# Moving z's turn, q and k's projection, the token units and one expert load inside a software-pipelined transformer cycle

**Profiler page.** The page is one execution under the profiler, slowest core; times in us unless marked ns, Lnnn a source line. Parts: engine busy times, 40 slices in busy tenths (PEclk is TensorE's granted clock), DMA queues, the critical chain, the costliest instruction groups (busy, mean ns, idle before and its releaser), DMA issues.

```text
span 281.8 us, 6982 instructions
## 1 busy us (share of the span) xinstructions
PE 244.3 (87%) x2711; PEld 202.4 (72%) x2711; DVE 191.2 (68%) x420; ACT 140.2 (50%) x220; POOL 124.8 (44%) x177
## 2 busy tenths in 40 slices
PE   8999986997997879998896598989898989897894
PEld 8799776765675667776666486868686868685673
DVE  2994765857687758697855337676767676758644
ACT  4860310633323142524355256767676767676460
POOL 6000120111236345647474144868686858664421
PEclk9999999898899999999999689999999999999998
DMA  6999030305437282743332312626363625343422
GB/s 220 416 386 464 9 87 11 87 12 125 139 72 218 50 220 57 206 121 96 89 85 63 73 37 45 127 48 124 50 123 51 125 48 114 49 92 44 101 19 41
DMA packets 29903, 32.00 MB, mean 114 GB/s; under 512 B 3798, under 2 KB 26150, under 8 KB 29840
## 3 DMA queue, kind: packets, MB, share of 16 engines
q1 hardware_dynamic: 25374, 28.39, 35.5%
q0 software_dynamic: 4080, 2.59, 7.2%
q10 hardware_dynamic: 418, 0.58, 0.6%
HBM read 16.24 MB, written 5.95 MB: 79 GB/s over the span
## 4 chain that ended last, share of the span: by engine, by line
PE 66%; DVE 18%; ACT 5%; issue 4%; DMA 3%; SPq 1%; POOL 1%; DVEq 0%; POOLq 0%; ACTq 0%
PE s_ps L1268 13%; PE e_ps L1194 13%; DVE nmax L968 10%; PE e_ps L1462 8%; PE s_ps L1194 8%; PE m_ps L1253 4%; PE m_ps L1447 4%; ACT probs L663 3%; PE e_ps L1447 3%; DMA x_raw<-x 2%; PE m_ps L1410 2%; ACT hidT L715 1%; PE m_ps L1259 1%; PE m_ps L1381 1%; PE m_ps L1260 1%
## 5 line engine op out<-in xcount | busy, mean ns | idle before, releaser
L968 DVE TENSOR_REDUCE nmax<-s_ps 104x4 fp32r<-104x884 f32 (+1 forms) x60 | 61.9, 1073 | 29.2 <-PE s_ps L1268 29.1
L663 ACT ACTIVATE probs<-s_ps 104x888 f32<-104x888 f32 (+1 forms) x60 | 51.3, 907 | 40.3 <-PE s_ps L1268 39.8
L562 POOL DMA_INDIRECT out<-y_sb,idx_u x23 | 36.4, 1582 | 39.6 <-DMA out<-y_sb,idx_u 20.8
L1268 PE MATMUL s_ps<-pair_a 32*104 32x222 f32 (+1 forms) x504 | 34.9, 311 | 15.1 <-DVE nmax L968 10.0
L1268 PEld LDWEIGHTS s_ps<-pair_a 32*104 32x104 f32 (+1 forms) x504 | 21.3, 172 | 30.7 <-DVE nmax L968 15.7
L500 POOL TENSOR_TENSOR var_eps<-mv,eps_t 128x2 f32<-128x2 f32 x16 | 7.0, 437 | 66.4 <-DVE mv L933 66.3
L533 POOL DMA_INDIRECT z_slots<-z,slot_u x20 | 21.3, 1067 | 20.4 <-PE s_ps L1268 16.3
L1462 PE MATMUL e_ps<-w_now,hidT 128*128 128x128 f32 x184 | 25.6, 292 | 2.8 <-DVE zsT L1070 2.7
L1462 PEld LDWEIGHTS e_ps<-w_now,hidT 128*128 128x128 f32 x184 | 23.4, 204 | 4.3 <-issue 4.0
L1381 PE MATMUL m_ps<-probs,v_aug 104*32 104x221 f32 (+1 forms) x480 | 25.8, 353 | 0.0
L1194 PE MATMUL e_ps<-x_hi,w_hi 128*128 128x248 f32 (+3 forms) x88 | 20.1, 361 | 4.4 <-DVE hT L825 4.4
(11 more groups left out here) (163 smaller groups left out, 515.5 us busy)
## 6 DMA issues: line engine op xcount, KB each, us to landing
pair_a<-qk SPq DMA_DIRECT2D x64, 111.0 KB
w_sb<-w SPq DMA_DIRECT2D x8, 512.0 KB
pair_b<-qk SPq DMA_DIRECT2D x32, 111.0 KB
w_raw<-wt SPq DMA_DIRECT2D x6, 512.0 KB, 9.8
x_raw<-x SPq DMA_DIRECT2D x6, 512.0 KB, 10.3
z_slots<-z SPq DMA_DIRECT2D x1, 1518.0 KB, 14.3
zs<-z_slots SPq DMA_DIRECT2D x7, 198.0 KB
x_raw<-x SPq DMA_DIRECT2D x4, 256.0 KB, 5.7
```

The lines of the kernel that those rows point to most:

```text
L562: g.indirect_dma_start(rows, bass.IndirectOffsetOnAxis(ap=idx_u[:, at:at + 1], axis=0), y_sb[:, n % 2, i, :], None, compute_op=ALU.add).th ...
L663: s.activation(probs[0:n, blk, 2 * f:2 * f + 2].rearrange("p t u n -> p t (u n)"), s_ps[0:n, 2 * f:2 * f + 2, 0:2 * NE], ACT.Exp, scale=DH ...
L968: v.tensor_reduce(nmax[0:n, blk, 2 * f:2 * f + 2, MAX_ROW[0]:MAX_ROW[1] + 1:2], src, AX_X, ALU.max, negate=True).then_inc(max_ready, 1)
L1268: mm = pe.matmul(dst[0:n, i, u * NE:(u + 1) * NE], a[rs, u, N0 * blk:N0 * blk + n], b[rs, u, :], start=start, stop=stop)
```

**Old kernel.**

| what | value |
|---|---|
| time, median of 3 runs | 293.25 us (283.29, 293.25, 294.13) |
| the profiled execution | 283.87 us, span 281.8 us |
| TensorE matmul (PE) | busy 244.3 us, 87% |
| TensorE weight load (PEld) | busy 202.4 us, 72% |
| VectorE (DVE) | busy 191.2 us, 68% |
| ScalarE (ACT) | busy 140.2 us, 50% |
| GpSimd (POOL) | busy 124.8 us, 44% |
| mean granted clock | 0.973 |

**Computes.**

```python
h = _L0_tok_ref(x, W0, b0, pos0, W1, b1, pos1, W2, b2, pos2, scale_emb)   # (16, 221, 128)
h = h + _L0_attn_ref(_layernorm(h, axis=-1), w_qkv, w_agg, b_agg)
h = h + _L0_ffn_ref(_layernorm(h, axis=-1), expert_weights, expert_indices, w1, w2)
...
scores = jnp.einsum('bhnd,bhmd->bhnm', q, k) / sqrt(Dh)      # 8 heads of 16
attn = jax.nn.softmax(scores, axis=-1)
sa = jnp.einsum('bhnm,bhmd->bhnd', attn, v)
out = jnp.einsum('bnd,ed->bne', sa, w_agg) + b_agg
...
for e in range(8):                                           # top 2 of 8 for each token
    h = jax.nn.gelu(xg @ w1[e], approximate=False)
    y = jnp.where((bin_ids == e)[:, None], h @ w2[e], y)
out = jnp.zeros((T, hs), x.dtype).at[token_ids].add(w * y)
```

**Modification.** On TensorE, z of batch c+1 is turned between the first half of the first scores and the product with v of its own cycle, no longer at the end of the cycle before; q and k are projected before the second experts' tile of hidden; h is turned after the first half of the second scores in expert cycles. PLAN has a sixth entry, for token steps ahead of the second half of the first scores, and spreads the same 264 steps in another way. VectorE evacuates a token unit and zsT earlier; ScalarE copies q and k before the second gelu; two x_lo subtractions come one cycle earlier. SyncE issues load_zs(1) ahead of place_qk(8).

```diff
--- before.py
+++ after.py
@@ -90,8 +90,8 @@
 UNIT_AT = {0: 0, 1: 127, 2: 190}
 
 
-PLAN = {-2: (3, 11, 0, 0, 0), -1: (4, 6, 0, 16, 20), 0: (4, 8, 0, 6, 10), 1: (2, 6, 2, 5, 6), 2: (3, 7, 2, 4, 6),
-        3: (4, 9, 4, 8, 8), 4: (4, 10, 4, 8, 14), 5: (4, 8, 4, 8, 12), 6: (2, 5, 2, 5, 10)}
+PLAN = {-2: (0, 3, 11, 0, 0, 0), -1: (0, 4, 6, 0, 12, 12), 0: (16, 8, 0, 0, 7, 8), 1: (0, 5, 4, 0, 9, 6), 2: (0, 5, 5, 0, 9, 5),
+        3: (0, 4, 5, 0, 16, 10), 4: (0, 8, 8, 0, 14, 6), 5: (0, 8, 8, 0, 12, 6), 6: (0, 5, 4, 0, 9, 6)}
 
 
 PLACES = 6
@@ -141,7 +141,7 @@
     ends, at = {}, 0
     for c in sorted(PLAN):
         for half in range(2):
-            much = sum(PLAN[c][2:] if half else PLAN[c][:2])
+            much = sum(PLAN[c][3:] if half else PLAN[c][:3])
             for s in LEFT[at:at + much]:
                 if s == steps_of(s[0])[-1]:
                     assert s is LEFT[at + much - 1], (c, half, s)
@@ -453,6 +453,8 @@
 
             for c in range(-1, BATCH + 1):
                 n = c - E0
+                if n == 0:
+                    load_zs(1)
                 if c + 1 < BATCH:
                     place_qk(c + 1)
                 if 1 <= c <= EXPERTS // 2:
@@ -461,8 +463,6 @@
                     for i in range(2):
                         sp.wait_ge(scattered[i], 16 * TOP_K * len([b for b, t in FFN_TILES if b % 2 == i]))
                     load_zs(0)
-                if n == 0:
-                    load_zs(1)
                 if 0 <= n < ROUNDS - 2:
                     load_zs(n + 2)
                 if 0 < c <= FFN_B:
@@ -774,9 +774,9 @@
                 if n == 0:
                     qk_high(c + 1)
                 gelu(n, 0)
-                gelu(n, 1)
                 if n > 0:
                     qk_high(c + 1)
+                gelu(n, 1)
                 gelu(n, 2)
                 if experts:
                     load_table(ACT.Exp)
@@ -1124,18 +1124,17 @@
                     qk_low(c + 1)
                     if c >= 0:
                         take_max(c)
+                if (c, 0) in UNIT_ENDS:
+                    hT_evac(UNIT_ENDS[(c, 0)])
                 if n >= 0:
+                    zsT_evac(n + 1)
                     if c + 2 < BATCH:
                         late_h_copy(c + 2)
-                    zsT_evac(n + 1)
-                    if c + 2 < BATCH:
                         ln_stats(c + 2)
                 if c - 1 >= 0:
                     turn(c - 1)
                 if c == BATCH - 1:
                     last_pads(c)
-                if (c, 0) in UNIT_ENDS:
-                    hT_evac(UNIT_ENDS[(c, 0)])
                 if c - 1 >= 0:
                     norm(c - 1)
                 if n < 0:
@@ -1153,9 +1152,9 @@
                     v.tensor_copy(sel_r[:].rearrange("p u n -> p (u n)"), c_sb[:, C_SEL:C_FREE]).then_inc(consts_r, 1)
                 if 0 < c + 1 < BATCH:
                     v_copy(c + 1)
+                if c == 0:
+                    lo_x(8)
                 if c == 1:
-                    lo_x(8)
-                if c == 2:
                     lo_x(9)
                 if 0 <= c - 1 < BATCH - 2:
                     residual(c - 1)
@@ -1520,36 +1519,37 @@
                     continue
                 n = c - E0
                 here, ahead1, ahead2, behind = 0 <= c < BATCH, 0 <= c + 1 < BATCH, c + 2 < BATCH, c - 1 >= 0
-                p1, p2, pm, p3, p4 = PLAN.get(c, (0, 0, 0, 0, 0))
+                p0, p1, p2, pm, p3, p4 = PLAN.get(c, (0, 0, 0, 0, 0, 0))
                 if here:
                     s1(c, 0)
+                if ahead1:
+                    z_turn(c + 1)
                 if behind:
                     pv(c - 1)
+                tok_some(p0)
                 if here:
                     s1(c, 1)
-                tok_some(p1)
                 if n == 0:
                     zs_turn(0)
-                else:
-                    hidden(n, 1)
                 if ahead1:
                     project_qk(c + 1)
                 if n == 0:
                     hidden(n, 0)
-                    hidden(n, 1)
+                hidden(n, 1)
                 hidden(n, 2)
                 if ahead2 and n < 0:
                     h_turn(c + 2)
-                tok_some(p2)
+                tok_some(p1)
                 if here:
                     place_max(c)
+                tok_some(p2)
                 if n >= 0:
                     zs_turn(n + 1)
-                if ahead2 and n >= 0:
-                    h_turn(c + 2)
                 tok_some(pm)
                 if here:
                     s2(c, 0)
+                if ahead2 and n >= 0:
+                    h_turn(c + 2)
                 tok_some(p3)
                 down(n, 0, 1 if n == ROUNDS - 1 else 2)
                 if here:
@@ -1563,8 +1563,6 @@
                 tok_some(p4)
                 if n >= 0:
                     hidden(n + 1, 0)
-                if ahead2:
-                    z_turn(c + 2)
 
 
 def constants(np):
```

**Predicted.** TensorE was taken as the bound, busy 244.3 of 281.8 us. From 283.9 us, less 5, 1.7, 3 and 3, came about 271; with the spread of runs, 273 us was put likeliest, range 266 to 283.

**Outcome.** New time over old: 0.9341, so faster.

| | before | after |
|---|---|---|
| time, median | 288.27 us of 4 runs (283.15 to 294.13) | 264.26 us of 4 runs (263.9 to 265.81) |
| the profiled execution | 283.87 us, span 281.8 us | 264.59 us, span 262.8 us |
| mean granted clock of it | 0.973 | 0.997 |
| PE busy | 244.3 us, 87% | 241.1 us, 92% |

The ratio is 0.9341, with a 95% interval of 0.9275 to 0.9407: faster by 6.6%. Two of the four runs of before took about 10 us more than the others, as runs of it do whose mean clock is 0.93 in place of 0.98; the ratio leaves them out, and no run of after was like that.

What follows compares the result with a forecast made beforehand.

Steps and rivals of the forecast that it cites:

- The load: First expert cycle: second experts' load issued ahead of six placements lands near 153, removing TensorE's idle, 5 us less.
- the lower clock behind it: First expert cycle: granted clock of 0.79 against 1.00 later should mostly go with the gap, some 1.7 us.
- The token cycles: Token cycles: better filled halves and earlier hT evacuation win 3 us, net of 0.3 us a cycle given back.
- the sum: Whole kernel: 283.9 us for the profiled execution, less 5, 1.7, 3 and 3, is about 271.
- What was to be given back: Token cycles: fewer token steps ahead of place_max give back 0.3 us a cycle.
- The later expert cycles: Six later expert cycles: z's turn, earlier zsT evacuation and later h turn shorten waits, 0.5 us each, 3 us.
- new waits for q_max and the aggregation: Later expert cycles: these new waits take back some of the gain; no separate size given.
- The way to slower: q and k's projection waits for o_raw, refilled halves starve place_max: 1.5 us in each of 14 cycles; slower 0.02.

**Why the prediction was right in its direction and low in its size.**

**The main cause.** The kernel became 6.6% faster because TensorE waits less, and two edits hold most of the gain. Moving the second experts' load ahead of the six placements in SyncE's queue is worth 8.0 us: with it alone undone the kernel took 272.3 us against 264.26. Cutting the token steps anew is worth 8.2 us: with the old counts alone put back it took 272.49. z's turn between the scores and the product with v adds 2.2 us (266.46 without it). Both large ones can pay twice, since a wait of TensorE can be followed by a stretch at a lower granted clock. In the first expert cycle this was so each time: 0.85 in both profiled kernels with the load behind the placements and 1.00 in the six with it ahead. In the token cycles only some waits were followed by it.

**The load: right.** The forecast was that TensorE's wait of 5.15 us goes and that the lower clock behind it goes too, 6.7 us together. The cycle fell from 22.77 to 15.42 us, 7.4 us. With the load back behind the placements the wait was 5.54 us and the cycle 7.5 us longer. The load lands about as forecast, 2.7 us after its issue. The Trainium skill, page "DMA: Bandwidth & Descriptors", section "Anatomy of one DMA — SWDGE (gpsimd) path", gives about 2 us as the fixed cost of a transfer, which it puts down mostly to the receipt of the last write; the 2.74 us before and 2.72 us after agree in size, on another issuing path, and no run here shows the part of the receipt. An estimate from that page's figures, 2.0 us fixed and 0.5 us for 198 KB at 436 GB/s, says that a load of this size gains more from an earlier issue than from fewer bytes.

**The token cycles: the step that failed.** They were to give 3 us net and gave 9.1 (100.50 to 91.36). The mechanism was named, better filled waits and an earlier evacuation of hT, but this term was mis-sized by a factor of three. The 18.6 us of waits for maxima, probs and hT that the prediction read are those of the whole span; 12.7 of them lay in the token cycles, and it counted on 3. They fell to 3.8, and all waits of TensorE there fell from 14.8 to 6.0 us, which is 8.8 of the 9.1.

Two smaller parts are also missing from the sum. It priced the lower clock in the first expert cycle alone, while the clock before was 0.88 and 0.89 in cycles 0 and 1 and 1.00 after. What that cost in cycle 0 can be read from the kernel with only the load moved, which had the same wait of 2.17 us and no lower clock: 13.42 us against 14.56. Two such stretches are an estimated 2 us. Against this the token cycles after carry 12 steps more, taken from cycle -1, an estimated 1.6 us by eight steps in 1.10 us. One of the waits that went, 1.28 us for an x_lo subtraction in cycle 2, was not named in the prediction at all.

Which edit did it: with the old counts alone put back, the waits in these cycles were 10.7 us, so the rest of the change took 4.1 us of waits and the new counts 4.7. In that profiled run waits of 1.83 and 1.30 us were followed by clocks of 0.88 to 0.90, and the seven cycles took 98.78 us. When a few steps were then moved from ahead of the second scores to behind them, two waits of 1.30 us went and their two cycles fell by 4.7 us, with 3.4 us left over all the token cycles behind cycle 0. The steps of before and after in the rows of TensorE:

```profile
47.27 0.36 PE L1268 MATMUL s_ps<-pair_a 32*117 32x222 f32 x4 [2.17 <-DVE nmax L968]
...
48.78 1.68 PE L1253 MATMUL m_ps<-zT,wqkv_sb 128*128 128x221 f32 x4
...
67.51 0.72 PE L1194 MATMUL e_ps<-x_hi,w_hi 128*128 128x504 f32 x2 [1.84 <-DVE hT L825]
...
68.91 2.47 PE L1194 MATMUL e_ps<-x_hi,w_hi 128*128 128x504 f32 x5
```

```profile
45.08 1.10 PE L1193 MATMUL e_ps<-x_lo,w_hi 128*128 128x252 f32 x8
...
46.74 1.01 PE L1252 MATMUL m_ps<-zT,wqkv_sb 128*128 128x221 f32 x4
...
63.91 2.32 PE L1193 MATMUL e_ps<-x_hi,w_hi 128*128 128x504 f32 x9 [0.18 <-DVE hT L825]
```

In cycle 0 before, TensorE waits 2.17 us for the maxima and then projects q and k in 1.68 us; after, sixteen steps stand in that place and the projection takes 1.01. In cycle 1 before, it waits 1.84 us for hT and five steps then take 2.47 us; after, the wait is 0.18 and nine steps take 2.32. That is 0.49 us a step against 0.26, about the ratio of the clock's two levels, 1.2 and 2.4 GHz. In cycle 0 the lower clock was not bound to the wait: with only the load moved, the same wait of 2.17 us was followed by a projection of 0.91 us. The Trainium skill, page "TensorE: Matmul & The Clock Gate", section "What's actually happening", has a hardware monitor that sets the clock by how busy the array has lately been and knows only these two rates; the two durations of a step agree with two such rates.

**What was to be given back: not seen as a loss.** Fewer steps ahead of place_max, the product that turns the maxima for the second scores, were to cost 0.3 us a cycle. Over the seven cycles after, the wait there is 0.7 us in all, once, in cycle 0.

**The later expert cycles: right in kind, too large.** Six of them were to give 0.5 us each, 3 in all, and gave 1.0 (84.41 to 83.45) to 1.6. They fell from 14.07 us (84.41 / 6) to 13.8 (82.81 / 6, in the run with only the load put back, whose order there is that of the changed kernel). The wait for zsT (2.7 us over the six) and that for the gelu ahead of h's turn (1.6) went as forecast, and that for the maxima went from 3.2 to 1.6. But waits for probs (1.6) and for o_T ahead of the aggregation (1.3) came in; that TensorE now reaches the serial chain of VectorE and ScalarE sooner would explain it, and was not tried. The forecast had named new waits for q_max and the aggregation, and only the second shows. The modelled busy time of the same matmuls also grew by 1.5 us (76.86 to 78.32), which isn't explained. One cycle of the profiled run after took 14.50 us, with ScalarE's copy of z 0.75 us late, and no other run shows it.

**The total.** The sum gave 271 us, and 273 was put down as the likeliest, because runs of before had spread to 294. No run after spread, and the median of 264.26 us lies 1.7 us below the low end of the range, 266: the range missed it. Of the 6.7 us between it and the sum, the token cycles alone are 6.1. The stretch ahead of the first scores (1.1), the first expert cycle (0.7) and the end (0.4) gave more than was counted, and the later expert cycles 2.0 less.

**The way to slower** did not come: the projection of q and k right behind the scores waited for o_raw 1.0 us in all, in four places of 0.3 us at most, against the 1.5 us a cycle that it would have needed together with place_max.

**Left open.** Why the same wait, of 1.83 or of 2.17 us, is followed by a lower clock in one profiled run and not in another was not tried. Nor was it tried to undo the earlier x_lo subtractions or the earlier evacuations alone. Nor is it explained why cycle 14 fell from 11.66 to 10.90 us, but stood at 11.69 with the load back. The 1.1 us ahead of the first scores go with the 12 steps that cycle -1 lost: with the old counts put back the first scores started 1.5 us later. Part may be chance, as with only the load moved, which changes nothing there, they started at 43.95 us against 44.43 before.

**What to carry to other kernels.**

Read which instructions stand ahead of a small load in its queue, as well as when its data is ready: here six placements held the queue for 4.8 us, 1.1 of them waiting for data of their own, ahead of a load that could have left 5 us earlier, and two moved lines gave 7 to 8 us. Price a wait of TensorE by the matmul durations and the granted clock behind it too: here removing two waits of 1.3 us gave their cycles 4.7 us, and one of 5.3 us gave 7.5. Take such a clock cost in one profiled run as possible and not as certain: it came behind some of these waits and not behind others. When a unit ends in a shared bank, put other work of TensorE between its end and the first step of the next, so that the evacuation is hidden.

**What the runs showed of the hardware.**

- A wait of TensorE as short as 1.30 us was followed by a lower clock: with the old counts put back, cycle 3 had 0.90 and its aggregation's two matmuls took 0.76 us against 0.47.
- The fall is not certain. Behind the same wait of 1.83 us in cycle 0 the clock of the cycle was 0.88 with the old counts, 0.89 with the sixteen steps between the halves of the first scores moved behind them, and 1.00 with the old counts and a few steps moved behind the second scores' first half. Behind 2.17 us there it was 0.88 in the kernel before and 1.00 with only the load moved. In cycle 3 the kernel before waited 1.83 us and kept 1.00, where a wait of 1.30 us in another kernel was followed by 0.90.
- One placement took SyncE about 0.6 us to issue, so that six of them took 3.7 us in a later expert cycle (2.42 + 1.24 us). In cycle 7 the six held the queue for 4.8 to 5.3 us (3.52 + 1.24 us before, 3.46 + 1.87 with the load back), because the third waited 1.1 us for VectorE's low part of q and k; in the longer case one of them also took 1.23 us.
